# Gated linear-attention layer: values of two groups of heads in one product of 256 columns, sums of squares placed inside the query products

## The diff under test

The values of two neighbouring groups are made together, in the even group of each pair: 24 matmuls of 256 columns into a PSUM bank of their own. VectorE copies one half for the even group and keeps the other in a buffer by batch; the odd group makes no values. The key weights move to another region, and the two low-rank weight chunks of a later layer, which lie there, are loaded behind the gated layer. The sums of squares of the step before are issued after the first two of the four query heads, not after all four. In the last batch GpSimd does its part of the norm after one weight chunk, not after two.

```diff
@@ (buffers and weight views)
+            with nc.sbuf_tensor("later_v", [P, 1024], F32) as lvs_t:
+                lvs = lvs_t[:, :].rearrange("p (b n) -> p b n", b=BATCH)
...
-        wkv1 = pair(wC, 4096, KT, 256)
+        wk1 = pair(wA, 5120, KT, P)
+        wv1 = pair(wC, 4096, KT, 2 * P)
@@ (weight chunks)
+        def of_heads(g, part):
+
+            return dram["w_l1a_kv"][g, :, :].rearrange("p (k a n) -> p a k n", k=KT, a=2)[:, part]
+
+        def key_chunk(g):
+
+            return of_heads(g, 0), "split", wk1[0][:, :, :], wk1[1][:, :, :]
+
+        def value_chunk(p, half):
+
+            at = slice(half * P, (half + 1) * P)
+            return of_heads((2 * p + half) % GROUPS, 1), "split", wv1[0][:, :, at], wv1[1][:, :, at]
...
-            for what, pr, cols in (("q", wq1, 2048), ("kv", wkv1, 1024), ("g", wg1, 2048), ("o", wo1, 2048)):
+            for what, pr in (("q", wq1), ("k", None), ("g", wg1), ("o", wo1)):
+                if what == "k":
+                    if g == 0:
+                        res += [value_chunk(0, 0), value_chunk(0, 1)]
+                    else:
+                        res += [key_chunk(g), value_chunk((g + 1) // 2, 1 - g % 2)]
+                    continue
...
+            "k0": [key_chunk(0)],
-            "l2f": chunks_of("w_l2f", w2f) + chunks_of("la_l2f", wla) + chunks_of("lb_l2f", wlb),
+            "l2f": chunks_of("w_l2f", w2f),
+            "b2f": bias_chunks("b_l2f", bias_l2f),
...
+            "lora": chunks_of("la_l2f", wla) + chunks_of("lb_l2f", wlb),
@@ GpSimd
                     if b == BATCH - 1:
-                        nextw(b, at, at + 4, "pq", 1)
+                        nextw(b, at, at + 2, "pq", 1)
                     if b or i is not None:
                         tail(g * BATCH + (b - 1))
+                    if b == BATCH - 1:
+                        nextw(b, at + 2, at + 4, "pq", 1)
...
-            straight("b2f")
             E.need_layer("res", 4)
+            straight("lora")
@@ VectorE, keys
-                        E.link(rope(lk, PS[:, 2:3, 0:SEQ], 1))
-                        E.sig(dve.tensor_copy(lv, PS[:, 2, 256:512]), "rk")
+                        ins = rope(lk, PS[:, 2:3, 0:SEQ], 1)
+                        if g % 2 == 0:
+                            E.link(ins)
+                            both = PS[:, 5, :].rearrange("p (t a d) -> p a t d", t=TT, a=2)
+                            dve.tensor_copy(lv.rearrange("p (t d) -> p t d", t=TT), both[:, 0])
+                            ins = dve.tensor_copy(lvs[:, b, :].rearrange("p (t d) -> p t d", t=TT), both[:, 1])
+                        E.sig(ins, "rk")
@@ TensorE
-                        E.sig(wide(0, wq1, b), "pq")
+                        wide(0, wq1, b, range(2))
+                        if b or i is not None:
+                            norms(g * BATCH + (b - 1))
+                        E.to(l, g * BATCH + b)
+                        E.sig(wide(0, wq1, b, range(2, GH)), "pq")
...
-                        product(PS[:, 2, 0:SEQ], [(wkv1[a][:, k, 0:P], xT(b, s)[:, k, :])
-                                                  for k in range(KT) for a, s in ((0, 0), (1, 0), (0, 1))])
-                        for t in range(TT):
-                            ins = product(PS[:, 2, SEQ + t * P:SEQ + (t + 1) * P], rows(b, t, wkv1, P, P))
+                        ins = product(PS[:, 2, 0:SEQ], [(wk1[a][:, k, :], xT(b, s)[:, k, :])
+                                                        for k in range(KT) for a, s in ((0, 0), (1, 0), (0, 1))])
+                        if g % 2 == 0:
+                            for t in range(TT):
+                                ins = product(PS[:, 5, t * SEQ:(t + 1) * SEQ], rows(b, t, wv1, 0, 2 * P))
...
-                        pe.matmul(PS[:, 7, :], lv[:, P:2 * P], lM[:, 512:1024], start=True, stop=False)
-                        E.sig(pe.matmul(PS[:, 7, :], lv[:, 0:P], lM[:, 1024:1536], start=False, stop=True), "py")
+                        v = lvs[:, b, :] if g % 2 else lv
+                        pe.matmul(PS[:, 7, :], v[:, P:2 * P], lM[:, 512:1024], start=True, stop=False)
+                        E.sig(pe.matmul(PS[:, 7, :], v[:, 0:P], lM[:, 1024:1536], start=False, stop=True), "py")
...
                         queries(b)
-                        if b or i is not None:
-                            norms(g * BATCH + (b - 1))
                         keys(b)
```

More of the change, by code:

```diff
@@ L562, in bias_chunks, with staged @@
             return [(dram[name][c:c + 512].partition_broadcast(P), "bias", view[:, c:c + 512], None) for c in range(0, n, 512)]
+        def of_heads(g, part):
[5 more added lines that the diff above has]
+            return of_heads((2 * p + half) % GROUPS, 1), "split", wv1[0][:, :, at], wv1[1][:, :, at]
+        def staged(slot, ch):
+            st = stage[:, slot, :]
+            return st.rearrange("p (k n) -> p k n", k=KT) if len(ch[2].shape) == 3 else st
         def group_chunks(g):
             res = []
-            for what, pr, cols in (("q", wq1, 2048), ("kv", wkv1, 1024), ("g", wg1, 2048), ("o", wo1, 2048)):
+            for what, pr in (("q", wq1), ("k", None), ("g", wg1), ("o", wo1)):
[5 more added lines that the diff above has]
+                    continue
                 src = dram["w_l1a_" + what]
                 h, l = (v.rearrange("p k n -> p (k n)") for v in pr)
-                for c in range(0, cols, 512):
-                    res.append((src[g, :, c:c + 512], "split",
-                                h[:, c:c + 512], l[:, c:c + 512]))
+                for c in range(0, 2048, 512):
+                    res.append((src[g, :, c:c + 512], "split", h[:, c:c + 512], l[:, c:c + 512]))
             return res
@@ L579, in build @@
             "b2a": bias_chunks("b_l2a", bias_attn),
-            "l2f": chunks_of("w_l2f", w2f) + chunks_of("la_l2f", wla) + chunks_of("lb_l2f", wlb),
+            "k0": [key_chunk(0)],
+            "l2f": chunks_of("w_l2f", w2f),
+            "b2f": bias_chunks("b_l2f", bias_l2f),
             "next": group_chunks(1)[:10],
-            "loop": group_chunks(0),
-            "b2f": bias_chunks("b_l2f", bias_l2f),
+            "loop": group_chunks(1),
+            "lora": chunks_of("la_l2f", wla) + chunks_of("lb_l2f", wlb),
             "l2a": chunks_of("w_l2a", wqkv["l2a"]) + chunks_of("wo_l2a", wo["l2a"]),
@@ L595, in build @@
         assert first["loop"] % 2 == 0 and NG % 2 == 0
-        WREADY = {1: "l0a", 3: "b1f", 6: "b2f", 7: "l2a", 9: "l3f", 10: "l3a"}
+        WREADY = {1: "l0a", 3: "b1f", 6: "lora", 7: "l2a", 9: "l3f", 10: "l3a"}
         LOADS_L2A = (0, 3, 5, 7, 9, 11, 13, 16)
@@ L612, in split @@
             E.wait(wload[slot], landed)
-            E.link(e.tensor_copy(hi, stage[:, slot, :]))
-            e.tensor_tensor(lo, stage[:, slot, :], f32(hi), ALU.subtract).then_inc(wprep[slot], 1)
+            E.link(e.tensor_copy(hi, staged(slot, ch)))
+            e.tensor_tensor(lo, staged(slot, ch), f32(hi), ALU.subtract).then_inc(wprep[slot], 1)
         def group_split(E, e, i, c):
@@ L621, in group_split @@
             else:
-                split(E, e, CHUNKS["loop"][(c + 10) % NG], c % 2, i * (NG * 8) + (16 + (first["loop"] + c - c % 2) * 8))
+                split(E, e, group_chunks(i + 1 if c < 4 else i + 2)[(c + 10) % NG], c % 2, i * (NG * 8) + (16 + (first["loop"] + c - c % 2) * 8))
         block = ctx.enter_context(nc.Block())
@@ L632, in _, with load @@
                     sp.dma_start(fa[:, 2048:2048 + 3 * 512].bitcast(I32), dram["k_l0f"]).then_inc(S["u8load"], 16)
-            def load(n, src, slot):
+            def load(n, ch, slot):
                 if n >= 2:
                     sp.wait_ge(wprep[slot], (n - slot) // 2)
-                sp.dma_start(stage[:, slot, :], src).then_inc(wload[slot], 16)
+                sp.dma_start(staged(slot, ch), ch[0]).then_inc(wload[slot], 16)
             for who in CHUNKS:
@@ L645, in _ @@
                             sp.wait_ge(wprep[c % 2], i * (NG // 2) + (first["loop"] + c - c % 2) // 2)
-                            sp.dma_start(stage[:, c % 2, :], ch[0]).then_inc(wload[c % 2], 16)
+                            sp.dma_start(staged(c % 2, ch), ch[0]).then_inc(wload[c % 2], 16)
                 else:
@@ L649, in _ @@
                         n = first[who] + c
-                        load(n, ch[0], n % 2)
+                        load(n, ch, n % 2)
             for b in range(BATCH):
@@ L771, in _ @@
             E.need_layer("res", 2)
+            straight("k0")
             straight("l2f")
+            straight("b2f")
             L = 4
@@ L1845, in weights, with wide @@
                     def weights(b, upto):
[L1847 to L1851, removed]
+                        if b == 0 and i is None:
+                            chunks_ready(pe, first["g0"] + 4 if upto == 4 else done["k0"])
+                        elif b == 0:
+                            chunks_ready(pe, first["loop"] - 10 + upto, i)
```

(13 more changed lines are left out.)

## The program it belongs to

```python
q = (hidden_states @ Wq.T).reshape(B, L, 32, 128)
k = (hidden_states @ Wk.T).reshape(B, L, 8, 128)
v = (hidden_states @ Wv.T).reshape(B, L, 8, 128)
q, k = _apply_rope(q, cos, sin), _apply_rope(k, cos, sin)
# scores q.k, weighted by a decay and by dt, applied to v, in chunks of 128 rows
rms = jnp.sqrt(jnp.mean(jnp.square(y), axis=-1, keepdims=True) + RMS_EPS)
y = y / rms * gnorm_w
gate = (hidden_states @ Wg.T).reshape(B, L, H, D)
y = y * (gate * jax.nn.sigmoid(gate))
return y.reshape(B, L, H * D) @ Wo.T
```

## The kernel as it stood

| | |
|---|---|
| time, median of 3 | 2383.16 us |
| profiled execution | 2396.15 us, span 2394.2 us |
| PE (matmuls) busy | 2098.2 us, 88% |
| PEld (weight loads) busy | 1626.9 us, 68% |
| DVE (VectorE) | 1364.5 us, 57% |
| ACT (ScalarE) | 1036.9 us, 43% |
| POOL (GpSimd) | 800.3 us, 33% |
| chain that ended last | PE 69%, DVE 14% |
| PE busy by fortieths of the span | 4688898795899999999999999688888878889987 |

### Its profile

One profiled execution on the slowest core, in us unless ns is written; L12 is line 12 of the kernel. 1 busy time (PEld: TensorE's weight loads), 2 busy tenths in 40 slices (PEclk: granted clock), 3 DMA queues, 4 the chain that ended last, 5 costly groups with the idle time before them and its releaser, 6 DMA issues.

```text
span 2394.2 us, 35168 instructions
## 1 busy us (share of the span) xinstructions
PE 2098.2 (88%) x13686; PEld 1626.9 (68%) x13686; DVE 1364.5 (57%) x2731; ACT 1036.9 (43%) x1835; POOL 800.3 (33%) x1019
## 2 busy tenths in 40 slices
PE   4688898795899999999999999688888878889987
PEld 4655565575788888878788888466666557666655
DVE  4477655355566666665657575545555525656543
ACT  2323333351455555555555555343444434334332
POOL 5539993373133324332324243470000333000001
PEclk9876888795999999999999999899898979999878
DMA  2000000110111112121212021120000100000000
GB/s 96 28 1 2 1 2 1 38 45 32 29 53 45 62 36 62 45 62 36 63 36 71 29 78 32 44 64 8 2 2 1 54 22 23 2 1 2 2 1 36
DMA packets 40436, 74.68 MB, mean 31 GB/s; under 512 B 4912, under 2 KB 5552, under 8 KB 40272
## 3 DMA queue, kind: packets, MB, share of 16 engines
q1 hardware_dynamic: 29248, 54.01, 6.8%
q10 hardware_dynamic: 10544, 17.83, 2.9%
q0 software_dynamic: 480, 0.60, 0.1%
HBM read 69.80 MB, written 2.23 MB: 30 GB/s over the span
## 4 chain that ended last, share of the span: by engine, by line
PE 69%; DVE 14%; POOL 5%; issue 5%; ACT 5%; DMA 2%; ACTq 1%; SPq 0%; DVEq 0%; POOLq 0%
PE PS L1554 42%; PE PS L1775 4%; PE PS L1673 3%; PE PS L1887 3%; PE PS L1733 2%; PE PS L1755 2%; DVE small L1241 2%; PE PS L1831 2%; PE PS L1726 1%; ACT fa L935 1%; PE PS L1751 1%; PE PS L1894 1%; PE PS L1897 1%; PE PS L1895 1%; DVE fa L1439 1%
## 5 line engine op out<-in xcount | busy, mean ns | idle before, releaser
L1554 PE MATMUL PS<-wC,xT 128*128 128x256 f32 (+3 forms) x1968 | 326.8, 322 | 17.7 <-DVE xT L1334 4.5
L1554 PEld LDWEIGHTS PS<-wC,xT 128*128 128x128 f32 x1968 | 282.2, 200 | 50.0 <-ACT fa L952 6.8
L1241 DVE TENSOR_REDUCE small<-PS 128x3 f32<-128x384 f32 (+1 forms) x384 | 213.4, 598 | 150.7 <-PE PS L1733 149.3
L935 ACT ACTIVATE fa<-PS 128x384 f32<-128x384 f32 (+1 forms) x384 | 180.7, 524 | 258.0 <-PE PS L1758 257.8
L613 POOL CAST wC<-stage 128x512 fp32r<-128x512 f32 x110 | 70.0, 636 | 498.0 <-PE PS L1554 388.5
L1554 PE MATMUL PS<-xT,wC 128*128 128x256 f32 x1728 | 229.5, 292 | 1.9 <-DMA scratch_G<-fa 1.9
L1554 PE MATMUL PS<-rt,wC 128*128 128x256 f32 x1728 | 228.3, 291 | 0.0
L1554 PEld LDWEIGHTS PS<-xT,wC 128*128 128x128 f32 x1728 | 214.4, 193 | 16.7 <-issue 13.1
L1554 PEld LDWEIGHTS PS<-rt,wC 128*128 128x128 f32 x1728 | 212.5, 191 | 15.3 <-issue 15.3
L1554 PE MATMUL PS<-wC 128*128 128x512 f32 x768 | 191.7, 406 | 22.8 <-POOL wC L783 22.8
L1554 PEld LDWEIGHTS PS<-wC 128*128 128x128 f32 x768 | 144.7, 189 | 70.1 <-issue 41.1
(11 more groups left out here) (265 smaller groups left out, 4028.1 us busy)
## 6 DMA issues: line engine op xcount, KB each, us to landing
fa<-scratch_G ACTq DMA_DIRECT2D x66, 256.0 KB, 4.2
stage<-in_w_l1a_q SPq DMA_DIRECT2D x36, 256.0 KB, 3.0
stage<-in_w_l1a_g SPq DMA_DIRECT2D x36, 256.0 KB, 3.1
stage<-in_w_l1a_o SPq DMA_DIRECT2D x32, 256.0 KB, 2.7
stage<-in_w_l1a_kv SPq DMA_DIRECT2D x18, 256.0 KB, 2.9
stage<-in_w_l2a SPq DMA_DIRECT2D x12, 256.0 KB, 2.6
stage<-in_w_l3a SPq DMA_DIRECT2D x12, 256.0 KB, 2.6
x<-in_x SPq DMA_DIRECT2D x4, 512.0 KB, 8.7
```

The lines of the kernel that those rows point to most:

```text
L935: E.sig(act.activation(V.pt[:, 2 * (i % 2) + j, 0:cols], PS[:, j, 0:cols], ACT.Exp, scale=c["scale"]), "pt")
L1241: E.sig(dve.tensor_reduce(nm[:, o_ % 2, 0:n, h:h + 1].rearrange("p t h -> p (t h)"), PS[:, 2 + j, 0:384 if c["causal"] else 512].rearrange ...
L1554: ins = pe.matmul(dst, a, b_, start=(i == 0), stop=(i == len(terms) - 1), skip_group_check=True)
```

## Expected

TensorE was taken to bound the gated layer. 12 ordinary pairs x 1.1 plus 4 x 0.4 gave 15 us, less 1 for the low-rank weights: 2383 - 14 = 2369 us, range 2346 to 2381 us.

## Measured

New time over old: 1.0311, so slower.

The changed kernel takes 2459.03 us (median of 4 runs, 2449.83 to 2473.24) against 2385.03 us for the kernel before (4 runs): a ratio of 1.0311, interval 1.0253 to 1.0369. It is 3% slower; the forecast was 2369 us, 0.6% faster. The profiled executions took 2449.83 and 2396.15 us.

The account below looks back on a forecast made before the run.

Parts of the forecast that it names:

- What bounds the layer: Gated layer: TensorE, busy 98.45 of 100 us at the full granted clock, sets the layer's time.
- Ordinary steps: Gated layer: even steps lose 0.2 us, odd ones keep about 1.3 of 2.79 us; 1.1 us gained per pair.
- the sum: Gated layer: 12 ordinary pairs x 1.1 us plus 4 x 0.4 us make 15 us gained.
- The last batch of each group: Gated layer: outputs already wait 1.55 us and VectorE splits weights in front; 0.4 us gained per pair.
- The sums of squares put forward: Norm chain: 24 matmuls (3.0 us) earlier speeds its front, not its end, which sits behind VectorE's keys.
- The way to the other side: Last batches: split copies and short-piece chunks delay VectorE, waits eat the saving, 4 us lost behind: 2388 us; slower 0.07.
- The two low-rank chunks loaded behind the layer: Behind the gated layer: now ahead of GpSimd's next statistics, they may give back a microsecond or two; left at 1.

## Review

### Why the prediction was wrong

The main cause of the loss is the order of GpSimd's work in the last batch of a group, the step in which GpSimd and VectorE also split the next group's weights: with the old order put back in the changed kernel the ratio to before fell from 1.0311 to 1.0038.

**What bounds the layer: right for the kernel before, not for the last batches after.** The prediction held that TensorE bounds the gated layer (98.45 of 100 us busy before, at a granted clock of 1.00), so that its time is the layer's time. In the changed kernel it was busy for 865 of 945 us of the layer, where it had been busy for 869 of 882: in the last batches a chain through the weight loads, GpSimd and VectorE set the end.

**Ordinary steps: the size right, in part by luck.** The forecast was that a step of an even group grows by 0.20 us and one of an odd group keeps 1.3 of the 2.79 us of value matmuls it loses, the rest becoming a wait for GpSimd's half of the norm. Measured: 28.16 us against 27.96, and 26.6 against 27.96, with a wait of 1.12 us before the outputs. The 23 ordinary steps measured gave 13 us together, as the sum had it. The working had VectorE's rope of the keys end 0.4 us sooner for want of a copy and 0.8 us sooner as the keys come earlier; with the 0.49 us by which the low halves had been early these terms make 1.7 us, not 1.3. In the step shown the low halves came only 0.65 us sooner after the squares (18.16 us, before 18.81). Two amounts that had no term nearly cancel: VectorE starts its rope 1.70 us later, as the signal that the queries are done stands behind the sums, and its last rope addition takes 0.43 us where it took 1.60 us beside a GpSimd product. With the sums of squares put back behind the queries an odd step took 27.10 us, so putting them forward is worth 0.45 us there.

**The last batch of each group: wrong, and this is the step that failed.** The prediction counted a gain of 0.4 us per pair of groups there, with a wait of the outputs for GpSimd and VectorE's weight splits in front of them as its only reasons. Measured, the 8 last batches went from 29.7 to 39.2 us on the mean, 76 us longer in all: 76 - 13 = 63 us is the layer's whole loss in the profiled executions.

**The main cause is GpSimd's order in that step**, a reordering of two calls that the prediction gave no term at all. GpSimd splits its second weight chunk behind its part of the norm and not ahead of it. Weights pass through two staging slots, one emptied by GpSimd and one by VectorE, and one engine issues all loads in order; so the load for VectorE's third chunk stands behind a load that waits for GpSimd's second split. VectorE is at that chunk before its products (the scores times their weights), and TensorE's product with the values needs those. In the trace VectorE stood 8.64 us at the load, and TensorE 3.54 us behind it. With the old order put back in the changed kernel the ratio to before fell from 1.0311 to 1.0038; with the new order alone put into the kernel before it rose to 1.0171, the layer by 48.4 us. With VectorE's third split put behind its products in that last kernel the last batches fell from 35.7 to 29.75 us, with the late loads still there, and the ratio from 1.0171 to 1.0056. So of the 48 us the order costs, 34 run through VectorE's place in line; the other 14 stay, as VectorE's late splits lengthen the step behind from 28.0 to 29.9 us.

**The sums of squares put forward: priced for one end only.** The prediction held that they speed the front of the norm chain but not its end, and put no cost on them. But the signal that the queries are done comes 1.70 us later, since it now stands behind them, and VectorE's rope and weight splits with it: that is the changed kernel's other long wait in the last batch shown, 5.31 us before the outputs. Ordinary odd steps still gain 0.45 us (27.10 to 26.65 us); last batches, where VectorE is the longest way, lose 3.5 us on the mean (29.73 to 33.26 us), 23 us of the layer net, part of it by the clock.

**The clock had no term.** In a last batch of the changed kernel with the order put back, with waits of 2.93 and 3.27 us close together, the granted clock fell from 1.00 to 0.50, that is from 2.4 to 1.2 GHz, and the 24 output matmuls took 8.48 us where they take 5.68 us at 1.00. The Trainium skill ("TensorE: Matmul & The Clock Gate", Part 1: The HAM clock gate) describes a gate that sets TensorE's clock by how busy it has been, to half when idle; the granted clock of 0.50 there agrees.

**The shared value product, the change's own idea, gives a small gain.** With it alone (order and sums as before) the kernel took 2389.03 us, ratio 0.9974 (0.9952 to 0.9996), and the layer was 7.8 us shorter in the profiled execution.

**The way to the other side was named, but at its smallest part.** It spoke of split copies and short pieces delaying VectorE's last-batch work. With the chunks loaded in long pieces, the amount of work unchanged, the ratio was still 1.0219. In the layer the parts are: the shared product -7.8 us, the sums forward +22.8 us, the order +47.8 us, together the 62.8 us measured (each from one profiled execution). The two low-rank chunks loaded behind the layer were given 1 us; no run isolates them.

### What to carry to other kernels

Price every hunk of a change, the two-line reorderings above all, and price it in the step that is already the tightest: here the 24 ordinary steps came out at the size that was computed, and the other 8 decided. Before a consumer of a shared staging ring is moved behind anything, follow the ring: which load waits for the freed slot, which loads queue behind that one, and what stands behind their consumer on its engine. Then put a split that waits for a load behind the work that the bounding engine wants next; and look on which engine's start a signal depends before work is put ahead of it.

### What the runs showed of the hardware

- A wait of 2 to 3 us can cost twice, once as a wait and once by the clock behind it, and its length alone does not tell whether. Waits of 0.64 us before the scores and 2.20 us before the outputs left the clock at 1.00; 2.93 and 3.27 us brought 0.50 and 2.8 us more of matmul time. Waits of 0.92 and 2.20 us left the 24 output matmuls at 5.7 us in two last batches and brought 7.33 us in a third. With GpSimd's new order alone in the kernel before, the waits of 4.65 to 5.16 us before the values slowed their matmuls each time: 2.08 us for a pair that takes 1.02 at 1.00, at a granted clock of 0.50 in the one measured.
- Matmuls of 128 columns are hardly cheaper than those of 256: 24 took 2.79 us, as against 3.04 us in the shared product, at a granted clock of 1.00. That is what makes pairing worth while.
- VectorE's addition of two 128x256 operands in on-chip memory took 0.43 us alone, and 1.60 to 2.56 us while GpSimd's 128x1024 product ran; its operations with one operand in PSUM were not held up (0.42 us each). The Trainium skill ("GPSIMD Engine Reference", 1. Specifications) says that GpSimd shares its way to that memory with VectorE instructions that have two inputs there; the trace agrees.
- 256 KB loads of the key and value weights in pieces of 512 B landed in 3.3 us on the median, in longer pieces in 3.0 us.
